# Output bias by the DMA queue instead of GpSimd, and the layer norm's mean and variance by `bn_aggr`

## The chip, the cores and the metric

One NeuronCore of a Trainium2 chip. The metric is the device time of one execution in microseconds. The core has TensorE (matrix products into eight PSUM banks), VectorE, ScalarE, GpSimd, and SyncE, which here only issues DMAs. Each engine runs its own instruction list in order and waits on semaphores. In the profile they are PE, DVE, ACT, POOL and SP.

## The reference

Input x is 8 sequences of 512 tokens with 256 channels, in float32. Two sublayers, each closed by a layer norm without weights:

```
u = x @ W_in + b_in ; short convolution of 3 taps over time
x0, x1, v = split(u, 3) ; v = v * x1
v = causal long convolution of v with a generated filter, + filter_bias
y = (v * x0) @ W_out + b_out
x = layernorm(x + y)                       # eps 1e-5, over 256 channels
probs = softmax(x @ gate.T) ; top 4 of 16 experts, renormalised
x = layernorm(x + sum of the 4 experts' outputs + shared expert)
```

The change lies in the sum x + y (with `b_out`) and in the mean and variance of both layer norms, and in the order of GpSimd's work.

## The kernel before, in words

**Batch stage** (`body(i)` on each engine, i = 0 to 8, one sequence each). The work of three sequences is interleaved: in `body(i)` TensorE does the long convolution and the output projection of batch i (`forward`, `inverse`, `project_out`), the input projection of batch i+1 (`project_u`), and gates, shared expert and slot ranks of batch i-1, whose normalised rows are `x1`. The input projection splits float32 numbers in two parts: `xT_hi` comes by a converting DMA that GpSimd issues (`round_x`, L628), and GpSimd makes `xT_lo = xT - xT_hi` (`rest_x`, L634).

VectorE in `body(i)`: `product` (fold into `V` L1398 and L1399, products L1473 and L1474, and so on) for the long convolution, the short convolution `conv` (L1384) of batch i+1, `logits`, `make_z` (L1391, `z = v * x1`, semaphore `dve_z`), `yx` (L1519), `top` (with `onehot`, L1601), `gated`, `residual` (L1649: r = projection + `xtok`, then the statistics L1402 and `norm_var`, L1409 to L1417), `add_shared`, `norm_scales`, `slots`, `end_rows` (L1660 to L1665).

ScalarE: `copy_even` (a PSUM bank to SBUF for the fold), the normalisation `x1` (L1190), `fill_rows` (L1235: the rows of a token, four copies, into `row`), the short convolution's first tap, `x0_taps`, `copy_zT`, and the root `sd` (L1220). At the end of `body(i)` it takes the root and then does `fill_rows(i-1)` for two of four token groups; `copy_even` of the next body stands behind that.

GpSimd: in a batch the two transfers and adds named above, `add_bias` (L640: `xtok += bout`, 128 x 1024), the four adds of the short convolution of x0 (`add_tap`, `add_newest`, L647 and L652), and sixteen scatters (`scatter`, L718, an indirect DMA of 128 rows each) that send the rows of one sequence to their experts' regions in HBM. `GROUPS` cuts these sixteen into pieces that stand between the other work.

There is one buffer `row` for batches 0 to 6. So `fill_rows(i)` on ScalarE and `end_rows(i)` on VectorE wait until all scatters of the batches before have landed: `scattered >= BATCH_ROWS * i`, with `BATCH_ROWS = 16 * 16`. And there is one `xtok`: SyncE loads it for batch i+1 when the two adds of `residual(i)` are done.

**Tile stage** (`tiles`): 144 tiles of 128 expert rows go through the expert products in turns of two tiles, software pipelined over all engines (`turn`). In its last third `last` sums five partial rows per token (`sum_parts` on VectorE, or `sum_one` on TensorE for the last ones), normalises and stores. Up to batch `TURN_B` = 5 GpSimd takes the power -0.5 of the variance; later ScalarE takes the root. The last sequence is normalised in two halves (`half_var`, `end_sqrt`, `half_end`).

GpSimd's list in `body(i)`, 2 <= i < 6, before:

```
wait pe_x1T ; scatters(i-2) n = 8..14
round_x(i+2)                       # waits pe_u
wait dve_z (batch i+1) ; add_bias(i)
scatter(i-2) n = 15
add_tap, add_newest (twice)        # x0 of batch i+1
wait dve_row (end_rows(i-1)) ; rest_x(i+2)
wait dve_slot, dve_row, act_row ; scatters(i-1) n = 0..7
```

Of the kernel before, what the change touches and what calls it, by code (L numbers as in the profile page):

```python
# [32 lines left out]
I32 = mybir.dt.int32  # L33
# [46 lines left out]
GROUPS = (range(8), range(8, 15), range(15, TT * TOPK))  # L80
# [61 lines left out]
def build(nc, io, out):  # L142
    ctx = ExitStack()
    with ctx:
# [20 lines left out]
        bout = sb("bout", [P, D])  # L165
# [20 lines left out]
        mdiff = sb("mdiff", [P, TT])  # L186
        msum = sb("msum", [P, TT])
# [46 lines left out]
        tab_row = bout[0:1, 0:NTILE].bitcast(I32)  # L234
# [4 lines left out]
        with ExitStack() as half:  # L239
# [67 lines left out]
        ln_bn, ln_mv, ln_var, ln_sd, ln_rstd, ln_nmr = (  # L307
            sem(n) for n in ("ln_bn", "ln_mv", "ln_var", "ln_sd", "ln_rstd", "ln_nmr"))
# [10 lines left out]
        pool_xb, pool_conv, pool_seen, dve_seen = (sem(n) for n in ("pool_xb", "pool_conv", "pool_seen", "dve_seen"))  # L319
# [15 lines left out]
        end_mv, end_var, end_root, end_rstd, end_nmr = (sem(n) for n in ("end_mv", "end_var", "end_root", "end_rstd", "end_nmr"))  # L335
# [5 lines left out]
        ARG_N, TOP_N, SLOT_N, YN = 7, 2 * TT + 4, 4, 6  # L341
        TAB_AT = ((0, 3, 7, 11), (17, 21, 25, 29))
        ZEROED = 9 + UC
# [129 lines left out]
        def _(sp):  # L473
            for dst, name in ((pe, "c_pe"), (fw1, "W1"), (fpar[:, :], "fpar")):
                sp.dma_start(dst, io[name]).then_inc(ld_net, 16)
# [11 lines left out]
            sp.dma_start(xtok[:, :, :], io["x"][0].rearrange("(t p) d -> p t d", p=P)).then_inc(ld_xtok, 16)  # L487
            sp.dma_start(w_out[:, :, :], io["W_out"].rearrange("(c p) n -> p c n", p=P)).then_inc(ld_out, 16)
            sp.dma_start(bout[:, :], io["b_out"].partition_broadcast(P)).then_inc(ld_out, 16)
# [24 lines left out]
            def body(i, q, h):  # L514
# [20 lines left out]
                if has_next(i):  # L535

                    sp.wait_ge(dve_r, 2 * (i + 1))
                    sp.dma_start(xtok[:, :, :], io["x"][i + 1].rearrange("(t p) d -> p t d", p=P)
                                 ).then_inc(ld_xtok, 16)
# [84 lines left out]
        def _(pool):  # L624
# [12 lines left out]
            def add_bias(i):  # L637

                pool.wait_ge(ld_xtok, 16 * (i + 1))
                nc.gpsimd.tensor_tensor(out=xtok[:, :, :], in0=xtok[:, :, :],  # L640
                                        in1=bout[:, :].unsqueeze(1).broadcast_to([P, TT, D]),
                                        op=ALU.add).then_inc(pool_xb, 1)

# [9 lines left out]

            round_x(1)
            pool.wait_ge(dve_z, DC)
# [4 lines left out]
            pool.wait_ge(ld_out, 32)  # L660
            add_bias(0)

            def body(i, q, h):
# [26 lines left out]
                if two_next(i):  # L690
                    if is0(i):
                        pool.wait_ge(ln_nmr, 1)
                    else:
                        pool.wait_ge(dve_row, 3 * i)
                    rest_x(i + 2)
                if not is0(i):

                    pool.wait_ge(dve_slot, SLOT_N * i)
                    pool.wait_ge(dve_row, 3 * i)
# [50 lines left out]
            def last(b, q, h, u):  # L750

                if 0 < b <= TURN_B and u == 0:
                    pool.wait_ge(ln_var, B + b)
# [10 lines left out]
        def _(pe_e):  # L764
# [96 lines left out]
            pe_e.wait_ge(ld_out, 32)  # L861
# [229 lines left out]
        def _(act):  # L1091
# [87 lines left out]
            def body(i, q, h):  # L1179
                if has_this(i):  # L1180
                    copy_even(i, 0, pe_fwd, act_even)
                    if not (is0(i) or is1(i)):
                        fill_rows(i - 2, q, range(2, TT))
# [14 lines left out]
                elif not is0(i):  # L1198
                    copy_x1T(i)
                if not has_this(i):  # L1200
# [103 lines left out]
            def drain_root(b):  # L1304

                act.wait_ge(ln_var, B + b + 1)
                sc.activation(sd[:, :], var[:, :], ACT.Sqrt).then_inc(drain_sd, 1)

            def end_sqrt(half):

                at = slice(half * END_HALF, (half + 1) * END_HALF)
                act.wait_ge(end_var, half + 1)
                sc.activation(sd[:, at], var[:, at], ACT.Sqrt).then_inc(end_root, 1)
# [28 lines left out]
        def _(dve):  # L1342
# [9 lines left out]
            ve.memset(mhalf[:, :], -0.5).then_inc(zeroed, 1)  # L1352
            ve.memset(tab_e[:, :], 0).then_inc(zeroed, 1)
# [50 lines left out]
            def norm_var(n):  # L1404


                even, odd = stats[:, :, 0:3], stats[:, :, 3:6]
                dve.wait_ge(ln_bn, TT * (n + 1))
                ve.tensor_tensor(mdiff[:, :], even[:, :, 1], odd[:, :, 1], ALU.subtract).then_inc(ln_mv, 1)  # L1409
                ve.tensor_tensor(msum[:, :], even[:, :, 1], odd[:, :, 1], ALU.add).then_inc(ln_mv, 1)  # L1410
                ve.tensor_tensor(var[:, :], even[:, :, 2], odd[:, :, 2], ALU.add).then_inc(ln_mv, 1)
                dve.wait_ge(ln_mv, 5 * n + 1)
                ve.tensor_tensor(mdiff[:, :], mdiff[:, :], mdiff[:, :], ALU.mult).then_inc(ln_mv, 1)
                dve.wait_ge(ln_mv, 5 * n + 3)
                ve.tensor_scalar(var[:, :], var[:, :], 1.0 / D, EPS, ALU.mult, ALU.add).then_inc(ln_mv, 1)
                dve.wait_ge(ln_mv, 5 * (n + 1))
                ve.scalar_tensor_tensor(var[:, :], mdiff[:, :], 0.25, var[:, :], ALU.mult, ALU.add).then_inc(ln_var, 1)  # L1417

            def norm_scales(n):
# [4 lines left out]
                ve.scalar_tensor_tensor(nmr[:, :], msum[:, :], -0.5, rstd[:, :], ALU.mult, ALU.mult).then_inc(ln_nmr, 1)  # L1424
# [218 lines left out]
            def residual(i):  # L1643

                after(dve, act_x1, TT * i)
                dve.wait_ge(pool_xb, i + 1)
# [4 lines left out]
                dve.wait_ge(dve_r, 2 * (i + 1))  # L1651
                for t in range(TT):
                    norm_stats(r, t)
                norm_var(i)

            def end_rows(i):

                if row_of(i) is row:
# [3 lines left out]
                ve.tensor_copy(row_of(i)[:, :, :, D + 1].bitcast(I32), dest[:, :].rearrange("p (t k) -> p t k", k=TOPK)  # L1662
                               ).then_inc(dve_row, 1)
                dve.wait_ge(dve_row, 3 * i + 2)
                ve.tensor_scalar(dest[:, :], dest[:, :], L * PARTS, None, ALU.add).then_inc(dve_row, 1)  # L1665
# [102 lines left out]
            def norm_end(b):  # L1768
# [7 lines left out]
                ve.scalar_tensor_tensor(nmr[:, :], msum[:, :], -0.5, rstd[:, :], ALU.mult, ALU.mult).then_inc(ln_nmr, 1)  # L1776

            def half_var(half):

                at, n = slice(half * END_HALF, (half + 1) * END_HALF), 5 * half  # L1780
                even, odd = stats[:, at, 0:3], stats[:, at, 3:6]
                dve.wait_ge(ln_bn, TT * (B + END_B) + TT - 1 + half)
                ve.tensor_tensor(mdiff[:, at], even[:, :, 1], odd[:, :, 1], ALU.subtract).then_inc(end_mv, 1)
                ve.tensor_tensor(msum[:, at], even[:, :, 1], odd[:, :, 1], ALU.add).then_inc(end_mv, 1)
# [87 lines left out]
```

## Time and profile before

| | us |
|---|---|
| median of 3 runs | 638.42 |
| lowest and highest | 638.38, 641.98 |
| the profiled execution, its own time | 642.2 |
| its span, first to last instruction | 640.4 |

In the profiled execution TensorE's mean granted clock is 0.93 of full speed. The profile gives each instruction's start and duration from the span's start; where two rows of one kind are merged, the row says x2 and the duration is that of both. A bracket at the end of a row is the idle time of the engine just before, and what ended it. A wait inside an instruction is not idle time; it is seen only as a duration longer than usual.

### The profile page before, as it was taken

The page shows a single profiled execution, that of the slowest core. Times are in us where ns is not written, and L with a number is a line of the kernel's source. Part 1 is how long each engine was busy: PE and PEld are TensorE (multiplying, and loading weights), DVE is VectorE, ACT ScalarE, POOL GpSimd, SP SyncE. Part 2 cuts the span into 40 slices and gives each one's busy share as a digit, 9 for nine tenths or more (in the row PEclk, how much of TensorE's full clock was granted, in tenths as well). Part 3 has the DMA queues.
Part 4 walks back from the last instruction along what each step waited for, and adds up shares of the span by engine and source line. Part 5 has one row for each costly group of instructions (what it writes and reads, how often), then busy time and mean ns, then how long its engine had stood idle before and what let it go on. Part 6 is the DMA issues. An engine that isn't in the chain of part 4 may idle for free.

```text
span 640.4 us, 11114 instructions
## 1 busy us (share of the span) xinstructions
PE 530.2 (83%) x3164; PEld 453.0 (71%) x3165; DVE 482.5 (75%) x1067; ACT 363.5 (57%) x769; POOL 377.0 (59%) x337
## 2 busy tenths in 40 slices
PE   4996999889898888988664688889989897988755
PEld 2785878677686677775453678888888786987643
DVE  5878799999899999999697453444445777687855
ACT  4635486748486574846082245656565565766653
POOL 0162216778868777885758565655565566466650
PEclk9898999999899999988956799999999998999968
DMA  7449122733324233229728545554557889789976
GB/s 250 131 109 353 33 67 74 244 116 134 111 92 141 91 128 101 96 95 324 236 80 257 177 137 162 151 168 144 164 157 218 292 276 310 239 290 316 338 256 226
DMA packets 72119, 116.58 MB, mean 182 GB/s; under 512 B 10006, under 2 KB 54103, under 8 KB 71770
## 3 DMA queue, kind: packets, MB, share of 16 engines
q1 hardware_dynamic: 42858, 61.86, 32.0%
q0 software_dynamic: 21136, 45.76, 20.9%
q10 hardware_dynamic: 8080, 8.41, 3.7%
q8 instruction: 22, 0.36, 0.3%
q14 instruction: 23, 0.19, 0.1%
HBM read 72.35 MB, written 47.87 MB: 188 GB/s over the span
## 4 chain that ended last, share of the span: by engine, by line
PE 27%; issue 6%; DVE 5%; DMA 4%; ACT 3%; another core or an unknown queue 2%; POOL 2%; SPq 1%; POOLq 0%; ACTq 0%; DVEq 0%
PE bank L992 7%; PE bank L994 6%; PE bank L993 6%; PE bank L1042 4%; DMA xt<-expert_rows 2%; PE bank L1015 2%; ACT xtT_hi L1258 1%; POOL token_parts L744 1%; DVE xtT_lo L1735 1%; PE bank L961 1%; PE bank L1074 1%; DVE w_lo L1568 1%; ACT ty L1269 1%; SPq L562 1%
## 5 line engine op out<-in xcount | busy, mean ns | idle before, releaser
L744 POOL DMA_INDIRECT token_parts<-ty,goes x144 | 142.6, 991 | 96.3 <-issue 30.2
L718 POOL DMA_INDIRECT expert_rows<-row,slot x112 | 132.2, 1180 | 44.3 <-issue 31.6
L992 PE MATMUL bank<-w_hi,xtT_hi 128*128 x288 | 89.8, 312 | 23.5 <-DVE xtT_lo L1735 16.0
L1735 DVE TENSOR_TENSOR xtT_lo<-bank,xtT_hi 128x512 fp32r<-128x512 f32 x72 | 49.5, 689 | 45.0 <-ACT xtT_hi L1258 34.4
L993 PE MATMUL bank<-w_lo,xtT_hi 128*128 x288 | 83.2, 289 | 0.0
L994 PE MATMUL bank<-w_hi,xtT_lo 128*128 x288 | 82.6, 287 | 0.0
L992 PEld LDWEIGHTS bank<-w_hi,xtT_hi 128*128 128x128 f32 x288 | 56.2, 195 | 28.9 <-issue 28.7
L1258 ACT CAST xtT_hi<-bank 128x512 fp32r<-128x512 f32 x72 | 43.0, 597 | 53.1 <-remote 35.9
L1251 ACT ACTIVATE tsl<-bank 128x256 f32<-128x256 f32 x72 | 28.6, 397 | 59.9 <-PE bank L994 32.7
L1269 ACT ACTIVATE ty<-bank,xt 128x256 f32<-128x256 f32 x144 | 62.0, 495 | 0.0
L775 PE MATMUL bank<-zt,mats 128*128 128x256 f32 x256 | 57.6, 382 | 0.0
L1728 DVE TENSOR_TENSOR ta<-bank,tsl 128x256 f32<-128x256 f32 x72 | 30.1, 418 | 35.3 <-ACT tsl L1251 26.6
L993 PEld LDWEIGHTS bank<-w_lo,xtT_hi 128*128 128x128 f32 x288 | 56.5, 196 | 0.2
L994 PEld LDWEIGHTS bank<-w_hi,xtT_lo 128*128 128x128 f32 x288 | 56.5, 196 | 0.0
L992 PE MATMUL bank<-w_hi,taT_hi 128*128 x144 | 48.1, 334 | 5.9 <-issue 3.3
L775 PEld LDWEIGHTS bank<-zt,mats 128*128 128x128 f32 x256 | 47.9, 190 | 7.2 <-DVE slot L1635 1.1
L1042 PE MATMUL bank<-ident,xt 128*128 128x128 f32 x288 | 46.0, 279 | 4.8 <-DMA xt<-expert_rows 2.7
L1135 ACT ACTIVATE up<-bank,chan 128x512 f32<-128x512 f32 x48 | 33.1, 691 | 17.6 <-PE bank L797 14.5
L797 PE MATMUL bank<-xT_hi,w_in_hi 128*128 128x512 f32 x94 | 39.5, 420 | 3.7 <-POOL xT_lo L634 3.7
L1720 DVE TENSOR_TENSOR taT_lo<-bank,taT_hi 128x256 fp32r<-128x256 f32 x72 | 30.2, 419 | 16.0 <-ACT taT_hi L1245 8.1
L994 PE MATMUL bank<-w_hi,taT_lo 128*128 x144 | 41.5, 288 | 0.4 <-issue 0.4
L993 PE MATMUL bank<-w_lo,taT_hi 128*128 x144 | 41.6, 289 | 0.2 <-issue 0.2
(212 smaller groups left out, 1382.9 us busy)
## 6 DMA issues: line engine op xcount, KB each, us to landing
xt<-expert_rows SPq DMA_DIRECT2D x144, 129.0 KB
row<-token_parts SPq DMA_DIRECT2D x21, 640.0 KB
row_last<-token_parts SPq DMA_DIRECT2D x7, 640.0 KB
xT<-in_xT SPq DMA_DIRECT2D x8, 512.0 KB, 4.0
xtok<-in_x SPq DMA_DIRECT2D x8, 512.0 KB, 3.5
w_hi<-in_w POOLq DMA_DIRECT2D x1, 4096.0 KB, 17.0
w_lo<-in_w SPq DMA_DIRECT2D x4, 1024.0 KB, 8.6
xT_hi<-in_xT POOLq DMA_DIRECT2D x7, 512.0 KB, 4.6
```

What stands on the lines that cost most here:

```text
L718: pool.indirect_dma_start(out=rows_d, out_offset=bass.IndirectOffsetOnAxis(ap=slot[q][:, n:n + 1], axis=0), in_=src[:, n // TOPK, n % TOPK ...
L744: pool.indirect_dma_start(out=parts_d, out_offset=bass.IndirectOffsetOnAxis(ap=goes[:, q_ * UNROLL + u:q_ * UNROLL + u + 1].bitcast(U32), ...
L775: mm = te_.matmul(ps[:, part * D:(part + 1) * D], fwd[:, 2 * s + t, part * NF * P + f * P:part * NF * P + (f + 1) * P], src[:, 2 * s + t, ...
L797: mm = te_.matmul(bank[n % 2][:, :], w[:, c, m * P:(m + 1) * P], x[:, c, :], start=(c == 0 and part == 0), stop=(c == DC - 1 and part == 2))
L992: te_.matmul(ps, x_hi, w_hi, start=first, stop=False)
L993: te_.matmul(ps, x_hi, w_lo, start=False, stop=False)
L994: return te_.matmul(ps, x_lo, w_hi, start=False, stop=last)
L1042: mm = te_.transpose(bank[j % 2][:, (a * DC + c) * P:(a * DC + c + 1) * P], xt[:, at, c * P:(c + 1) * P], ident[:, :])
L1135: sc.activation(up[n][:, 2:], bank[n % 2][:, :], ACT.Identity, bias=b_in[:, m:m + 1]).then_inc(act_u, 1)
L1258: sc.copy(xtT_hi[:, v % 2, :, :, :].rearrange("p a c t -> p (a c t)"), bank[v % 2][:, :]).then_inc(t_xhi, 1)
L1269: sc.activation(ty[:, u, :], bank[6 + v % 2][:, n * D:(n + 1) * D], ACT.Identity, scale=xt[:, q_ * UNROLL + u, D:D + 1]).then_inc(t_yc, 1)
L1735: ve.tensor_tensor(xtT_lo[:, v % 2, :, :, :].rearrange("p a c t -> p (a c t)"), bank[v % 2][:, :], xtT_hi[:, v % 2, :, :, :].rearrange("p ...
```

## The change

1. `bout` is gone. SyncE loads the bias, repeated over partitions and token groups, into `xtok` (semaphore `ld_bias`); then GpSimd issues a DMA that adds x onto it (`accum_op`, `add_x`, semaphore `ld_xtok`). `add_bias` is gone.
2. `norm_var` and `half_var` are `bn_aggr` for each token group, into `mv` (mean, variance). Epsilon is the bias of the root on ScalarE, or, for GpSimd's power, one more VectorE add (`sum_var`). In `residual` the statistics of the first half stand before the add of the second.
3. `end_rows` writes the destination with the batch's offset in one instruction; `dest` is no longer advanced.
4. GpSimd's order, the same body as above:

```
add_x(i) ; round_x(i+2)            # waits ld_bias ; pe_u
wait pe_x1T, act_row ; scatters(i-2) n = 8..12
wait dve_z (batch i+1) ; rest_x(i+2)
scatters(i-2) n = 13, 14
add_tap, add_newest (twice)
scatter(i-2) n = 15
wait dve_slot, dve_row, act_row - 2 ; scatters(i-1) n = 0..7
```

5. In the last batch's body ScalarE does `fill_rows(5)` for groups 2 and 3 after `copy_x1T` instead of between the two `copy_even`.

The core of the diff:

```diff
-GROUPS = (range(8), range(8, 15), range(15, TT * TOPK))
+GROUPS = (range(8), range(8, 13), range(13, 15), range(15, TT * TOPK))
...
-            sp.dma_start(xtok[:, :, :], io["x"][0].rearrange("(t p) d -> p t d", p=P)).then_inc(ld_xtok, 16)
+            sp.dma_start(xtok[:, :, :], bias).then_inc(ld_bias, 16)
...
+            def add_x(i):
+
+                pool.wait_ge(ld_bias, 16 * (i + 1))
+                pool.dma_start(xtok[:, :, :], io["x"][bass.ds(i, 1)].rearrange("o (t p) d -> p (o t) d", p=P),
+                               accum_op=ALU.add).then_inc(ld_xtok, 16)
+
             round_x(1)
+            add_x(0)
             pool.wait_ge(dve_z, DC)
...
                 third = not (is0(i) or is1(i))
+                if not is0(i) and has_this(i):
+                    add_x(i)
+                if two_next(i):
+                    round_x(i + 2)
                 if third:
                     pool.wait_ge(pe_x1T, DC * i)
+                    if not (isinstance(i, int) and i >= B):
+                        pool.wait_ge(act_row, TT * (i - 1))
                     scatters(i - 2, q, groups_of(i - 2)[1])
...
-                if two_next(i):
-                    round_x(i + 2)
                 if has_next(i):
                     pool.wait_ge(dve_z, DC * (i + 2))
-                if not is0(i) and has_this(i):
-                    add_bias(i)
+                if two_next(i):
+                    rest_x(i + 2)
                 if third and has_this(i):
                     scatters(i - 2, q, groups_of(i - 2)[2])
...
-                if two_next(i):
-                    if is0(i):
-                        pool.wait_ge(ln_nmr, 1)
-                    else:
-                        pool.wait_ge(dve_row, 3 * i)
-                    rest_x(i + 2)
+                if third and has_this(i):
+                    scatters(i - 2, q, groups_of(i - 2)[3])
...
-                        pool.wait_ge(act_row, TT * i)
+                        pool.wait_ge(act_row, TT * i - 2)
...
-                    if not (is0(i) or is1(i)):
+                    if not (is0(i) or is1(i) or is_end(i)):
                         fill_rows(i - 2, q, range(2, TT))
...
+                if is_end(i):
+                    fill_rows(i - 2, q, range(2, TT))
...
-                    act.wait_ge(ln_var, i + 1)
-                    sc.activation(sd[:, :], var[:, :], ACT.Sqrt).then_inc(ln_sd, 1)
+                    act.wait_ge(ln_mv, TT * (i + 1))
+                    sc.activation(sd[:, :], mv[:, :, 1], ACT.Sqrt, bias=eps[:, :]).then_inc(ln_sd, 1)
...
+                for t in range(TT):
+                    dve.wait_ge(ln_bn, TT * n + t + 1)
+                    ve.bn_aggr(out=mv[:, t, :], in_=stats[:, t, :]).then_inc(ln_mv, 1)
...
-                dve.wait_ge(pool_xb, i + 1)
+                dve.wait_ge(ld_xtok, 16 * (i + 1))
...
-                dve.wait_ge(dve_r, 2 * (i + 1))
-                for t in range(TT):
-                    norm_stats(r, t)
+                    dve.wait_ge(dve_r, 2 * i + a + 1)
+                    for t in range(2 * a, 2 * a + 2):
+                        norm_stats(r, t)
                 norm_var(i)
```

## Rows read from the trace of the kernel before

**Rows 1.** Windows: one batch; busy us of PE, PEld, DVE, ACT, POOL, clock, DMA.
```profile
208.00:245.00 37.00, 32.08 (x170) 26.14 (x169) 36.38 (x73) 23.78 (x36) 28.92 (x24) 1.00 0.33 110
```
**Rows 2.** Timeline of DVE, the fold one batch later; columns start, us, engine, line.
```profile
254.74 0.69 DVE L1398 TENSOR_TENSOR V<-even,bank 128x512 f32<-128x512 f32 x1
```
**Rows 3.** Timeline of all engines, one steady batch.
```profile
201.64 1.28 DVE L1391 TENSOR_TENSOR vc<-vc,x1c 128x512 f32<-128x512 f32 x2
...
205.47 2.98 DVE L1601 TENSOR_TENSOR onehot<-eidx,i 128x256 f32<-128x256 f32 x1
205.79 2.37 POOL L640 TENSOR_TENSOR xtok<-xtok,bout 128x1024 f32<-128x1024 f32 x1
...
208.34 1.01 POOL L718 DMA_INDIRECT expert_rows<-row,slot  x1 [0.18 <-issue]
...
209.37 1.28 POOL L647 TENSOR_TENSOR x<-x,prod 128x512 f32<-128x512 f32 x1
...
212.34 0.73 DVE L1409 TENSOR_TENSOR mdiff<-stats 128x4 f32<-128x4 f32 x1
...
213.13 1.13 POOL L652 TENSOR_TENSOR x<-x,up 128x512 f32<-128x512 f32 x1
...
213.26 1.02 DVE L1415 TENSOR_SCALAR var<-var 128x4 f32<-128x4 f32 x1
...
214.62 1.98 ACT L1235 COPY row<-x 128x1024 f32<-128x1024 f32 x2
...
217.41 0.69 DVE L1398 TENSOR_TENSOR V<-even,bank 128x512 f32<-128x512 f32 x1
217.56 2.37 POOL L634 TENSOR_TENSOR xT_lo<-xT,xT_hi 128x1024 fp32r<-128x1024 f32 x1 [3.30 <-DVE dest L1665]
...
218.73 2.27 DVE L1473 TENSOR_TENSOR prod<-V,spec 128x1024 f32<-128x1024 f32 x1
```
**Rows 4.** Timeline of DVE in the last batch.
```profile
292.62 1.23 DVE L1473 TENSOR_TENSOR prod<-V,spec 128x1024 f32<-128x1024 f32 x1
...
308.88 0.39 DVE L1601 TENSOR_TENSOR onehot<-eidx,i 128x256 f32<-128x256 f32 x1
...
317.26 1.29 DVE L1649 TENSOR_TENSOR r<-bank,xtok 128x512 f32<-128x512 f32 x2 [4.14 <-POOL xtok L640]
...
320.02 0.16 DVE L1409 TENSOR_TENSOR mdiff<-stats 128x4 f32<-128x4 f32 x1
...
320.58 0.16 DVE L1417 SCALAR_TENSOR_TENSOR var<-mdiff,var 128x4 f32<-128x4 f32 x1
```
**Rows 5.** Timelines of PE and of POOL in the last batch.
```profile
311.86 3.72 PE L829 MATMUL bank<-w_out,yx 128*128 128x256 f32 x16 [1.04 <-DVE yx L1519]
...
314.82 2.35 POOL L640 TENSOR_TENSOR xtok<-xtok,bout 128x1024 f32<-128x1024 f32 x1
```
**Rows 6.** Line L628 (`xT_hi`, seven transfers of 512 KB).
```profile
DMA to landing us min/median/max: 4.3/4.6/12.9
```
**Rows 7.** DMA, 210.0 to 210.5 us and 210.5 to 211.0 us; packets, MB, share.
```profile
q0 software_dynamic: 38, 0.09, 51.9%
...
DMA packets 0, 0.00 MB, mean 0 GB/s; under 512 B 0, under 2 KB 0, under 8 KB 0
```
**Rows 8.** Timeline of POOL, first and ninth scatter after `xT_lo`.
```profile
220.07 1.79 POOL L718 DMA_INDIRECT expert_rows<-row,slot  x1
...
233.14 0.96 POOL L718 DMA_INDIRECT expert_rows<-row,slot  x1 [0.30 <-issue]
```
**Rows 9.** Timeline of batch 0's residual.
```profile
65.90 0.69 DVE L1649 TENSOR_TENSOR r<-bank,xtok 128x512 f32<-128x512 f32 x1 [4.23 <-PE bank L829]
...
67.70 0.69 DVE L1649 TENSOR_TENSOR r<-bank,xtok 128x512 f32<-128x512 f32 x1 [1.11 <-PE bank L829]
```
**Rows 10.** Timeline of the tail, ScalarE.
```profile
636.06 0.38 ACTq L1331 DMA_DIRECT2D out_y<-xtok  x1
...
636.49 0.20 ACT L1313 ACTIVATE sd<-var 128x2 f32<-128x2 f32 x1 [0.46 <-DVE var L1791]
```

More of the change, by code:

```diff
@@ L185, in build @@
         var = sb("var", [P, TT])
-        mdiff = sb("mdiff", [P, TT])
-        msum = sb("msum", [P, TT])
+        mv = sb("mv", [P, TT, 2])
+        mean = mv[:, :, 0]
         sd = sb("sd", [P, TT])
@@ L473, in _ @@
         def _(sp):
+            bias = io["b_out"].partition_broadcast(P).unsqueeze(1).broadcast_to([P, TT, D])
             for dst, name in ((pe, "c_pe"), (fw1, "W1"), (fpar[:, :], "fpar")):
@@ L537, in body @@
                     sp.wait_ge(dve_r, 2 * (i + 1))
-                    sp.dma_start(xtok[:, :, :], io["x"][i + 1].rearrange("(t p) d -> p t d", p=P)
-                                 ).then_inc(ld_xtok, 16)
+                    sp.dma_start(xtok[:, :, :], bias).then_inc(ld_bias, 16)
             load_xT(1)
@@ L1304, in drain_root @@
             def drain_root(b):
[L1306 to L1307 removed]
+                act.wait_ge(ln_mv, TT * (B + b + 1))
+                sc.activation(sd[:, :], mv[:, :, 1], ACT.Sqrt, bias=eps[:, :]).then_inc(drain_sd, 1)
             def end_sqrt(half):
                 at = slice(half * END_HALF, (half + 1) * END_HALF)
[L1312 to L1313 removed]
+                act.wait_ge(end_mv, END_HALF * (half + 1))
+                sc.activation(sd[:, at], mv[:, at, 1], ACT.Sqrt, bias=eps[:, :]).then_inc(end_root, 1)
             def end():
@@ L1775, in norm_end @@
                     dve.wait_ge(drain_rstd, b - TURN_B + 1)
-                ve.scalar_tensor_tensor(nmr[:, :], msum[:, :], -0.5, rstd[:, :], ALU.mult, ALU.mult).then_inc(ln_nmr, 1)
+                ve.scalar_tensor_tensor(nmr[:, :], mean, -1.0, rstd[:, :], ALU.mult, ALU.mult).then_inc(ln_nmr, 1)
             def half_var(half):
-                at, n = slice(half * END_HALF, (half + 1) * END_HALF), 5 * half
-                even, odd = stats[:, at, 0:3], stats[:, at, 3:6]
                 dve.wait_ge(ln_bn, TT * (B + END_B) + TT - 1 + half)
-                ve.tensor_tensor(mdiff[:, at], even[:, :, 1], odd[:, :, 1], ALU.subtract).then_inc(end_mv, 1)
-                ve.tensor_tensor(msum[:, at], even[:, :, 1], odd[:, :, 1], ALU.add).then_inc(end_mv, 1)
-                ve.tensor_tensor(var[:, at], even[:, :, 2], odd[:, :, 2], ALU.add).then_inc(end_mv, 1)
-                dve.wait_ge(end_mv, n + 1)
-                ve.tensor_tensor(mdiff[:, at], mdiff[:, at], mdiff[:, at], ALU.mult).then_inc(end_mv, 1)
-                dve.wait_ge(end_mv, n + 3)
-                ve.tensor_scalar(var[:, at], var[:, at], 1.0 / D, EPS, ALU.mult, ALU.add).then_inc(end_mv, 1)
-                dve.wait_ge(end_mv, n + 5)
-                ve.scalar_tensor_tensor(var[:, at], mdiff[:, at], 0.25, var[:, at], ALU.mult, ALU.add).then_inc(end_var, 1)
+                for t in range(half * END_HALF, (half + 1) * END_HALF):
+                    ve.bn_aggr(out=mv[:, t, :], in_=stats[:, t, :]).then_inc(end_mv, 1)
             def half_end(half):
@@ L1804, in last @@
                     norm_var(B + b - 1)
+                    if b <= TURN_B:
+                        dve.wait_ge(ln_mv, TT * (B + b))
+                        ve.tensor_scalar(var[:, :], mv[:, :, 1], EPS, None, ALU.add).then_inc(sum_var, 1)
                 if b and u == 4:
```

53 lines of the change are left out of this document (17 added, 36 removed).

## The prediction

> **What bounds the kernel now.** I read the windows by stage first, for which engine is full; then a timeline of one steady batch on all engines, for what delays it; then the end of the batch stage, its chain of waits and the end of the run. The first 320 us are the eight batches of the attention half, about 37 us each. In a window one batch long VectorE is busy for 36.4 of 37 us [rows 1], and between two batches' first fold (`V`, L1398) 37.33 us pass [rows 2, 3]. I call z the end of `make_z` for the next batch (202.92 in the batch shown: 201.64 + 1.28) and V the start of that fold. Old z to V: 217.41 - 202.92 = 14.5 us [rows 3]; old V to the next z is the rest of 37.33, about 22.8.
>
> Much of that "busy" time is waiting inside an instruction. `onehot` (L1601) takes 2.98 us where batch 7's takes 0.39, and runs beside GpSimd's `xtok` add (L640); `mdiff` (L1409) takes 0.73 where it takes 0.16 alone, beside a convolution add (L647); L1415 takes 1.02 where it takes 0.17, beside GpSimd's L652 (0.17 is its median by line); and the first product (L1473) takes 2.27 instead of 1.23, beside `xT_lo` (L634) [rows 3, 4]. Each ends when the GpSimd instruction ends. So per batch VectorE loses 2.6 + 0.6 + 0.85 + 1.05 = 5.1 us to GpSimd's adds. In the last batch it stands idle 4.14 us because GpSimd comes to the `xtok` add only after fifteen scatters [rows 4, 5]; that is the one GpSimd wait of the stage that is visible as idle time. The chain of waits goes through this add, so it counts in full. From 347 us on the tile stage is another story, with its own chain on TensorE; whatever is gained before it moves it forward as a whole.
>
> **The change, part by part.**
> *Bias add removed (eight times 2.37 us on GpSimd), an accumulating transfer added.* Issuing costs GpSimd about 0.8 us, as `xT_hi`'s does (L628, read by line: 0.70 to 0.91). Its landing is not in this trace. Nearest row: the converting transfer L628 of the same 512 KB, from the same queue, 4.3 to 4.6 us, 12.9 when the 6 MB of expert weights are in the way [rows 6]. I take 4.6 and keep 12.9 as the far end; below 4.3 I see no reason. The bias load takes the place of x's load on SyncE's queue, with the same trigger and size, and has some 15 us before anyone needs it: nothing.
>
> *`xT_lo` moved to right after z.* It stands now where the bias add stood, so that in the middle batches the stall of `onehot` may stay or go; the product's stall (1.05) goes in batches 2 to 6, and 0.8 in batch 1 (2.01 there): -6.05 us in all. GpSimd no longer waits there for the last of `end_rows`.
>
> *The scatters' new order is where the gain is taken back.* After z GpSimd now does: `xT_lo` 2.37, two scatters 0.17 + 1.02 + 0.30 + 1.02, the four convolution adds 214.26 - 209.37 = 4.9, a gap of 0.17, and only then scatter 15, at z + 10.0. Before, that last scatter was issued at z + 5.4 (208.34) [rows 3]. A scatter's last packets lie in the half microsecond that begins 1.66 us after its start, and none in the next [rows 7]: with its semaphore about 2.2 us, so z + 12.2. ScalarE's `fill_rows(i-1)` and VectorE's `end_rows(i-1)` wait for exactly this (`scattered` >= 256(i-1), one buffer `row`), and queued behind the two row copies on ScalarE is `copy_even`, without which VectorE can't fold. From the start of the row copies to V are 217.41 - 214.62 = 2.79 us [rows 3]. New V: z + 15.0, against z + 14.5. All stalls before it on VectorE (4.0 us) become idle time. So the four middle batches (3 to 6; z to V was 14.5 to 14.8 there) pay +0.45 each: +1.8 us. With the product's stall gone the period is about 36.7 instead of 37.3.
>
> Does GpSimd keep up? Rows 0 and 1 are full at z + 14.2; eight scatters take 13.1 us (233.14 - 220.07) [rows 8], to z + 27.4; two issues 1.6; five scatters 6.6: z + 35.7, 1 us before the next z. `xT_hi` lands after the accumulating transfer in the same queue: z + 27.4 + 4.6 + about 3.6 = 35.6, again 1 us early.
>
> *Mean and variance.* Six dependent small instructions take 0.72 us (L1409 start to L1417 end) [rows 4]. Four `bn_aggr`: between 4 x 0.08 (the spacing of small independent instructions) and 4 x 0.42 (a whole `bn_stats`, read by line); I take 0.1 each, as they read six elements: 0.4, so -0.3, bounds -0.4 to +1.0. Together with one instruction less in `end_rows` (0.2) it is -0.5 in batch 2's z to V, where VectorE is the path and no scatter gates yet; in batches 3 to 6 it is hidden by the scatter gate. The residual split in halves fills the 1.11 us wait for TensorE in batch 0 [rows 9] with two statistics: with the aggregation -1.1 us.
>
> *The last batches.* In batch 6's body there is no `xT_lo`, so scatter 15 goes at z + 7.6 and lands at z + 9.8; VectorE gets rid of its stalls, but ScalarE's copies put V at z + 12.5 (9.8 + 2.79) against 13.8 (291.30 - 277.48 in the same timeline): -1.3. In batch 7 ScalarE normalises before filling rows 2 and 3, which brings the gates and `logits` some 0.2 us forward; the accumulating transfer is issued before eight scatters instead of the add behind them, about 302 us, and lands by 307, 5 us before its use. Then `residual` is bound by TensorE: project_out begins at 311.86 [rows 5] (in the times of before, now about 310.4) and is half done 1.9 us later, done after 3.7; second half of r at 314.1 instead of 317.9, two statistics behind it instead of four, aggregation: another -3.5. What is late next is TensorE here, nothing of GpSimd.
>
> *The tail.* The last variance is ready 0.5 us sooner, but ScalarE issues the first half's store until 636.44 and takes the root at 636.49 [rows 10]: nothing. In the sums of the tile stage the chain doesn't touch these instructions: nothing.
>
> **Sum** against the profiled execution (642.2, span 640.4): -1.1 - 0.8 - 0.5 - 5.25 + 1.8 - 1.3 - 3.5 = -10.65 us, 631.5. The median of the runs shown is 638.42; the profiled one is near their slowest. In proportion, 638.42 x 631.5 / 642.2 = 627.8; I say 628.
>
> **Rivals.**
> *The gate and the small costs eat more.* Landing 2.9 instead of 2.2 us (+0.7 in four batches), `bn_aggr` at 0.42 (+1.25 in three places), adds that now run beside the slot instructions. For it: GpSimd has only 1 us of slack, and every unit it is late is a unit of period. Against: VectorE has 4 us of slack before V. -10.65 + 2.8 + 3.8 = -4: 634.4.
> *The add of the last batch is late all the same*, because 4 MB of w_lo cross it: loses up to 3.5: 631.5. Against: 5 us of margin.
> *Slower: the accumulating transfer holds `xT_hi`.* Place: GpSimd's queue; `rest_x(i+2)` right after z waits for `xT_hi`, which is queued behind it, and behind `rest_x` stand the scatters, the adds and the gate. It decides from a landing of 5.7 us (4.6 plus the margin of 1.1); each us above costs one in each of four batches. Even at 8.4 us, over 1% slower from about 10; at 12.9: +28.8 - 10.65 = +18, 656. For it: nothing in this trace accumulates, and both ends stand on one queue. Against: L628's landings, seven with a median of 4.6 [rows 6].
> A rule speaks for this rival. The Trainium skill ("Collectives: The Full Stack", The bandwidth ceiling) says that an add in a DMA needs two source reads and that the read side then sets a pace half that of a copy. No run here shows it; an estimate by that page, with the whole of L628's landing doubled to 9.2 us, would be +14 - 10.65 = +3.4, 641.7, and with only its data time doubled no change of the forecast.
> *Better:* scatters speed up where VectorE idles (1.02 instead of 1.4 us) and the last batch gains more: 622.
>
> **Chances.** Forecast 0.50 (624 to 631.5), better 0.08, gate and small costs 0.20, late add 0.06, slow transfer 0.16, of which 0.10 slower by over 1% and the rest near even. About 1% is what a measurement of this kernel can tell from no change (the runs shown spread over 0.6%). Faster 0.66, same 0.23, slower 0.11. Range 621 to 641.
>
> **What would show it.** V to V 36.7 us; L1473 at 1.23 throughout; ScalarE's row copies starting about 12.2 us after z on a DMA's landing, VectorE idle before `end_rows` or V; no wait for GpSimd before r in batch 7, its statistics ending near 310; tile stage unchanged in length. Wrong if `xT_lo` starts later than z (the transfer), if the periods fall to 33 us (the gate isn't there), or if the tile stage changes its length by more than 2 us.

## The result, and the profile after

The changed kernel takes 657.05 us (median of ten runs, 655.59 to 660.43), the kernel before 639.36 (ten runs, 635.69 to 643.48): 1.0279 times as long, 95% interval 1.0249 to 1.0308. The forecast was 628, with a range of 621 to 641. The profiled execution took 656.23 us, its span is 654.4. The ratios in this document leave out executions more than 1.5% above the fastest of their kernel; the medians in us are of all.

I read the profile after in the order in which the prediction had named its signs: the times from z to V and from V to z, then what stands at the end of each. z and V are taken from the timeline of VectorE as before (end of the two `vc` instructions; start of the first fold). All in us:

| stretch | before | after | forecast |
|---|---|---|---|
| V to next z, batches 1 / 2 to 6 | 22.47 / 22.74 | 21.69 / 21.69 | 21.7 / 21.7 |
| z to V, batch 1 | 11.08 | 9.77 | 10.0 |
| batch 2 | 11.50 | 11.05 | 11.0 |
| batch 3 | 14.52 | 21.25 | 15.0 |
| batch 4 / 5 / 6 | 14.78 / 14.49 / 14.59 | 18.02 / 17.53 / 19.36 | 15.0 |
| batch 7 | 13.82 | 22.52 | 12.5 |
| last V to the end of the last `r` | 27.25 | 27.19 | 23.8 |
| from there to the end of the span | 321.85 | 318.85 | as before |

Everything that the change removes has gone, nearly to a tenth. All of the loss is in z to V of five batches. (z of batch 1 comes 1.64 us earlier, but so does the first fold of the run, at 37.41 instead of 39.04; between the two lie 21.30 us now and 21.31 before. That part is the start of the run, not the change.) Timeline of the changed kernel, all engines, from the z of batch 4 (165.86) to its V; columns are start, duration, engine, line, and in brackets the idle time before with what ended it:

```profile
164.58 1.28 DVE L1392 TENSOR_TENSOR vc<-vc,x1c 128x512 f32<-128x512 f32 x2
...
166.12 2.37 POOL L634 TENSOR_TENSOR xT_lo<-xT,xT_hi 128x1024 fp32r<-128x1024 f32 x1
...
169.41 0.40 DVE L1594 TENSOR_TENSOR onehot<-eidx,i 128x256 f32<-128x256 f32 x1
...
173.02 0.37 SPq L539 DMA_DIRECT2D xtok<-in_b_out  x1
...
173.70 0.36 DVE L1410 BATCH_NORM_AGGREGATE mv<-stats 128x2 f32<-128x6 f32 x4
...
174.70 1.09 POOL L645 TENSOR_TENSOR x<-x,up 128x512 f32<-128x512 f32 x1
...
175.94 0.98 POOL L716 DMA_INDIRECT expert_rows<-row,slot  x1 [0.15 <-issue]
...
181.27 1.05 ACT L1235 COPY row<-x 128x1024 f32<-128x1024 f32 x1 [6.88 <-DMA expert_rows<-row,slot]
181.27 0.19 DVE L1653 TENSOR_TENSOR row<-m,rden 128x16 f32<-128x16 f32 x1 [4.21 <-DMA expert_rows<-row,slot]
...
183.88 0.69 DVE L1399 TENSOR_TENSOR V<-even,bank 128x512 f32<-128x512 f32 x1 [2.34 <-ACT even L1169]
...
185.20 1.23 DVE L1466 TENSOR_TENSOR prod<-V,spec 128x1024 f32<-128x1024 f32 x1
```

Against [rows 3]: `onehot` takes 0.40 instead of 2.98, the product 1.23 instead of 2.27, and the variance is one group of 0.36. The last scatter is issued at z + 10.1 (175.94; forecast z + 10.0), and it holds ScalarE and VectorE together, as the forecast said. But its landing is there only at 181.27, 5.3 us later instead of 2.2. From the row copies to V are 2.61 us (2.79 before). So V comes at z + 18.0 instead of z + 15.0.

VectorE is no longer full. The window one batch long, same columns as [rows 1], shows it busy for 32.1 of 39 us instead of 36.4 of 37:

```profile
184.00:223.00 39.00, 33.43 (x169) 27.36 (x169) 32.10 (x69) 24.00 (x37) 27.98 (x23) 0.96 0.43 114
```

The view of waits from 60 to 350 us (total us, number, longest) names the same transfer for both engines, and one other:

```profile
ACT row L1235 <- DMA expert_rows<-row,slot: 43.8, 5, 11.2
...
DVE row L1653 <- DMA expert_rows<-row,slot: 30.7, 5, 8.9
POOL xT_lo L634 <- DMA xT_hi<-in_xT: 15.3, 2, 9.2
```

Five waits of the first kind, in batches 3 to 7. Of the two for `xT_hi`, the one of 9.2 us is in batch 1 and ends 0.5 us after z. The chain that ended last has them too: `expert_rows` stands in it as GpSimd's work (10%) and as a DMA (5%).

Why does it land late? The DMA view of the changed kernel, from just after the start of the bias load's packets (40 of them come before) to the row copies, and then the microsecond in which the scatter's first packets appear (for its packets before, [rows 7]):

```profile
DMA packets 536, 0.62 MB, mean 95 GB/s; under 512 B 32, under 2 KB 504, under 8 KB 536
## 3 DMA queue, kind: packets, MB, share of 16 engines
q1 hardware_dynamic: 488, 0.48, 40.7%
q0 software_dynamic: 48, 0.13, 5.1%
```
```profile
DMA packets 100, 0.14 MB, mean 136 GB/s; under 512 B 13, under 2 KB 85, under 8 KB 100
## 3 DMA queue, kind: packets, MB, share of 16 engines
q1 hardware_dynamic: 80, 0.07, 28.2%
q0 software_dynamic: 20, 0.06, 15.3%
```

(The first is 174.5 to 181.0, the second 179.0 to 180.0.) The half megabyte of bias (SyncE's queue, q1; issued at 173.02) needs nearly the whole 6.5 us, in which all queues together move 95 GB/s, and the 48 packets of the scatter (q0), issued in the middle of it, come out only at its end: 20 of them from 179 to 180 and 28 from 180 to 181. This load reads one row of 1 KB, `b_out`, 512 times. In the batch after, the load goes at the same place and the scatter (215.88) holds the row copies until 220.49, 4.6 us. My theory was therefore: the gate is as forecast, and the bias load, whose cost I had put at nothing, lengthens the scatter's landing.

Batch 7 shows the same with more in the way. Timeline, all engines, z at 285.84:

```profile
293.17 0.37 SPq L539 DMA_DIRECT2D xtok<-in_b_out  x1
...
293.44 0.98 POOL L716 DMA_INDIRECT expert_rows<-row,slot  x1 [0.15 <-issue]
293.65 12.66 SPq L528 DMA_DIRECT2D w_lo<-in_w  x4
...
305.75 1.05 ACT L1235 COPY row<-x 128x1024 f32<-128x1024 f32 x1 [11.21 <-DMA expert_rows<-row,slot]
```

The scatter is issued at z + 7.6, where the forecast has it, and takes 12.3 us, with the bias load ahead of it and 4 MB of expert weights behind. In batch 3 another wait comes first. Timeline of SyncE's queue and GpSimd, z at 122.92:

```profile
113.74 1.41 POOL L650 DMA_DIRECT2D xtok<-in_x  x1
114.09 1.13 SPq L520 DMA_DIRECT2D expert_rows<-in_c_pad  x1
...
114.56 1.35 POOL L628 DMA_DIRECT2D xT_hi<-in_xT  x1
...
129.24 2.35 POOL L634 TENSOR_TENSOR xT_lo<-xT,xT_hi 128x1024 fp32r<-128x1024 f32 x1 [6.10 <-DMA xT_hi<-in_xT]
```

`xT_lo` starts 6.3 us after z. The slow rival had exactly this wait, but in one batch only, in which 2 MB of padding rows are issued between the two transfers. In every other batch `xT_lo` starts 0.1 to 0.5 us after z.

### The profile page after: what moved, and what is told of

It is laid out like the page before. It is cut to its first block, busy times and chain, and to the rows that moved or that the text cites. A ratio compares the mean times of both kernels' runs of the same rounds, so it can differ in the third digit from the quotient of the medians.

```text
span 654.4 us, 11071 instructions
## 1 busy us (share of the span) xinstructions
PE 533.2 (81%) x3164; PEld 457.1 (70%) x3165; DVE 453.9 (69%) x1027; ACT 364.0 (56%) x769; POOL 369.5 (56%) x337
## 4 chain that ended last, share of the span: by engine, by line
PE 39%; POOL 16%; issue 11%; DMA 11%; DVE 11%; ACT 7%; another core or an unknown queue 3%; SPq 1%; ACTq 1%; POOLq 0%; DVEq 0%
POOL expert_rows L716 10%; PE bank L990 7%; PE bank L992 6%; PE bank L991 6%; DMA expert_rows<-row,slot 5%; PE bank L1040 4%; PE bank L773 3%; PE bank L795 2%; DMA xT_hi<-in_xT 2%; POOL x L640 2%; PE bank L1013 2%; ACT xtT_hi L1258 2%; PE bank L947 2%; POOL x L645 2%
## 5 line engine op out<-in xcount | busy, mean ns | idle before, releaser
L795 PE MATMUL bank<-xT_hi,w_in_hi 128*128 128x512 f32 x94 | 43.4, 461 | 26.5 <-ACT up L1133 26.5
L1235 ACT COPY row<-x 128x1024 f32<-128x1024 f32 x28 | 28.0, 1044 | 43.8 <-DMA expert_rows<-row,slot 43.8
L1719 DVE TENSOR_TENSOR ta<-bank,tsl 128x256 f32<-128x256 f32 x72 | 30.1, 418 | 25.1 <-issue 12.9
L1133 ACT ACTIVATE up<-bank,chan 128x512 f32<-128x512 f32 x48 | 32.6, 687 | 20.5 <-PE bank L795 17.3
L795 PEld LDWEIGHTS bank<-xT_hi,w_in_hi 128*128 128x128 f32 x94 | 19.9, 212 | 33.0 <-ACT up L1133 29.0
## 6 DMA issues: line engine op xcount, KB each, us to landing
w_lo<-in_w SPq DMA_DIRECT2D x4, 1024.0 KB, 15.2
```

Of the source, the lines that this page charges most:

```text
L795: mm = te_.matmul(bank[n % 2][:, :], w[:, c, m * P:(m + 1) * P], x[:, c, :], start=(c == 0 and part == 0), stop=(c == DC - 1 and part == 2))
L1133: sc.activation(up[n][:, 2:], bank[n % 2][:, :], ACT.Identity, bias=b_in[:, m:m + 1]).then_inc(act_u, 1)
```

## The experiments

Eleven kernels, in three lots, the kernel before beside each. Ratios are to the kernel before of the same lot (639.16, 638.58 and 639.93 us), with 95% intervals.

**The source of the load.** The bias load reads x instead, 512 different rows:

```diff
-            bias = io["b_out"].partition_broadcast(P).unsqueeze(1).broadcast_to([P, TT, D])
+            bias = io["x"][0].rearrange("(t p) d -> p t d", p=P)
```

> The load of the bias reads 512 different rows of x instead of one row of b_out 512 times (so the sum gets the first sequence's x in place of the bias); sizes, order and waits stay. Theory A (many reads of one row are slow, and the last scatter waits behind them on the DMA engines): that load takes 3.4 us instead of 8, the last scatter lands 2.2 us after its issue instead of 5.3, z to V falls from 17.5 to 15.1 us in batches 4 to 6, and the whole by 9 to 14 us, to about 646. Theory B (the place of the last scatter behind the adds is the cost, whatever is loaded): z to V stays, 655 to 658. Theory C (the accumulating transfer holds the queue): 655 to 658.

644.48 us, 1.0089 [1.0050, 1.0127], as theory A expected. Timeline of this kernel, batch 4 (z 165.19), and its DMA view for 174.5 to 181.0:

```profile
172.94 0.37 SPq L539 DMA_DIRECT2D xtok<-in_x  x1
...
175.87 0.98 POOL L716 DMA_INDIRECT expert_rows<-row,slot  x1 [0.15 <-issue]
...
178.38 1.99 ACT L1235 COPY row<-x 128x1024 f32<-128x1024 f32 x2 [4.07 <-DMA expert_rows<-row,slot]
```
```profile
q1 hardware_dynamic: 476, 0.47, 20.5%
```

Load and scatter are issued at the same times as in the changed kernel, to a tenth. The same 0.5 MB takes half the engines' time (20.5% instead of 40.7% of the same 6.5 us), it is through before 176 (all 476 packets lie in 174.5 to 176.0, at 314 GB/s), and the scatter lands in 2.5 us instead of 5.3. Packets of the load are as many and as large as before; only the rows that they read differ. What holds the scatter inside the DMA engines is not shown: in most of the 6.5 us they are busy for about 40% only. z to V in batches 4 to 7: 15.8, 15.5, 15.3, 17.1. This is about 12 us of the loss (0.019 of the time before), shown by one line.

**The gate.** Scatter 15 goes with 13 and 14, ahead of the four adds:

```diff
-GROUPS = (range(8), range(8, 13), range(13, 15), range(15, TT * TOPK))
+GROUPS = (range(8), range(8, 13), range(13, TT * TOPK), ())
```

> Scatter 15 goes out with 13 and 14, before the four convolution adds, 4.9 us earlier; all else stays. Theory B: ScalarE's row copies no longer wait for a landing in batches 3 to 6, and the last scatter leaves before the 4 MB of w_lo; z to V falls to about 12.5 us, the whole to 625 to 632. Theory A gives the same here, since this scatter leaves ahead of the slow load; if it did not, 650. Theory C: xT_lo stays late by what the accumulating transfer holds it, 655.

625.69 us, 0.9793 [0.9756, 0.9830], as expected. Timeline of this kernel, batch 5 (z 200.46):

```profile
205.83 0.96 POOL L716 DMA_INDIRECT expert_rows<-row,slot  x1 [0.30 <-issue]
...
206.62 0.37 SPq L539 DMA_DIRECT2D xtok<-in_b_out  x1
...
208.72 2.00 ACT L1235 COPY row<-x 128x1024 f32<-128x1024 f32 x2 [0.73 <-DMA expert_rows<-row,slot]
...
211.76 0.68 DVE L1399 TENSOR_TENSOR V<-even,bank 128x512 f32<-128x512 f32 x1
```

The slow load is still there, but now the scatter is issued before it (and is as good as landed when ScalarE arrives: 0.73 us of wait). z to V is 11.3 to 12.1 in batches 4 to 6 and 10.6 in batch 7, bound by VectorE's own instructions; V comes with no wait ahead of it in batches 4 to 6, and 0.55 us for TensorE in batch 7. That is 31 us from one scatter of sixteen. Batch 3 keeps its 19.3: that one is `xT_hi`'s.

**The weights behind the scatter.** Before the four loads of `w_lo`, SyncE waits for the last batch's scatters: `sp.wait_ge(scattered, BATCH_ROWS * 5)`.

> SyncE waits for the landing of batch 4's last scatter before it issues the four loads of w_lo. If these 4 MB are what makes that scatter land 12.3 us after its issue, then z to V of batch 7 falls from 22.5 us to about 15 and the whole by 6 to 8 us, to 650. If the slow load of the bias alone does it, 22.5 falls to no less than 18, and the whole by 0 to 4 us.

653.33 us, 1.0235 [1.0185, 1.0286]; this interval overlaps the changed kernel's, and the reading rests on the trace. z to V of batch 7 falls from 22.5 to 18.4. So of its 10.0 us over the forecast the weights make 4.1, not all. With the load from x's rows and the weights where they are it is 17.1 (above), 5.4 less. If the two effects add, load and weights account for 9.5 of the 10.0. No run takes both away at once with the gate in place, and with the bias from SBUF (below) this stretch is 14.7, 7.9 less by the source alone; so how the 10.0 split is not settled.

**No accumulation.** The transfer of x overwrites instead of adding, the line `accum_op=ALU.add` left out:

> The transfer of x overwrites the bias instead of adding to it (so the bias is left out of the sum); same size, queue and place. Theory C (the second read that adding needs makes it slow): xT_lo of batches 2 and 3 starts up to 6 us earlier, the whole falls by 6 to 18 us. Theories A and B: batch 2 gains at most 2 us, batches 4 to 6 nothing, 654 to 657.

654.47 us, 1.0249 [1.0209, 1.0288], against 1.0279 of the changed kernel: the two intervals overlap. In the trace `xT_lo` of batch 3 (z at 121.32) starts 3.3 us after z instead of 6.3, in the other batches as before:

```profile
124.63 2.36 POOL L634 TENSOR_TENSOR xT_lo<-xT,xT_hi 128x1024 fp32r<-128x1024 f32 x1 [4.07 <-DMA xT_hi<-in_xT]
```

The accumulation's price is 3.0 us where 2 MB lie between. In batches 4 to 6 `xT_lo` does not wait for the DMA in either kernel, so a later landing there would not show. The accumulation also costs GpSimd at the issue: a median of 1.43 us with `accum_op`, 0.80 without. The rival of a slow accumulating transfer falls as the main cause.

**The bias from SBUF.** The bias is loaded once into `bout`, and the per-batch load copies it from there by DMA:

```diff
-            bias = io["b_out"].partition_broadcast(P).unsqueeze(1).broadcast_to([P, TT, D])
+            bias = bout[:, :].unsqueeze(1).broadcast_to([P, TT, D])
```

> The bias lies in SBUF once per partition and is copied from there into the four token groups by a DMA, so nothing reads one row of HBM 512 times; the sum is complete and the order is the change's. Theory A (the repeated HBM row): like the run that read x, z to V 15.5 us in batches 4 to 6, 641 to 647 in all. If it were the mere presence of a second transfer, 653 to 658.

640.01 us, 1.0025 [1.0001, 1.0049], 1 us below what theory A expected. The scatter of batch 4 is issued at 175.24 and lands at 177.70 (2.5 us), z to V in batches 4 to 7 is 15.8, 15.7, 15.8, 14.7. This is the kernel that I had in effect predicted: a load that costs nothing. It still isn't faster. Batch 3 keeps its wait for `xT_hi` (z to V 20.95), and in batches 4 to 6 the gate comes later than z + 10.0. Timeline of GpSimd in this kernel, batch 4 (z 164.54):

```profile
164.09 1.29 POOL L720 DMA_INDIRECT expert_rows<-row,slot  x1 [0.30 <-issue]
165.41 2.38 POOL L638 TENSOR_TENSOR xT_lo<-xT,xT_hi 128x1024 fp32r<-128x1024 f32 x1
```

GpSimd is still at its scatters when z is there, so `xT_lo` starts 0.9 us after z and scatter 15 goes at z + 10.7. Its last batch also shows what my last term was about, timeline of this kernel:

```profile
304.24 1.43 POOL L654 DMA_DIRECT2D xtok<-in_x  x1
...
310.63 3.72 PE L831 MATMUL bank<-w_out,yx 128*128 128x256 f32 x16 [0.93 <-DVE yx L1516]
...
312.76 0.69 DVE L1646 TENSOR_TENSOR r<-bank,xtok 128x512 f32<-128x512 f32 x1 [0.97 <-PE bank L831]
...
314.39 0.69 DVE L1646 TENSOR_TENSOR r<-bank,xtok 128x512 f32<-128x512 f32 x1
```

The first half of `r` starts 2.1 us after TensorE does, the second when it is done, and from the last V to the end of `r` are 23.55 us instead of 27.25.

**One part alone: the norm.** Aggregation, halves of the residual and the shorter `end_rows`; order, loads and GpSimd's add as before the change:

```diff
-GROUPS = (range(8), range(8, 13), range(13, 15), range(15, TT * TOPK))
+GROUPS = (range(8), range(8, 15), range(15, TT * TOPK))
...
+                nc.gpsimd.tensor_tensor(out=xtok[:, :, :], in0=xtok[:, :, :],
+                                        in1=bout[:, :].unsqueeze(1).broadcast_to([P, TT, D]),
+                                        op=ALU.add).then_inc(ld_xtok, 1)
```

> The change's aggregation, residual in halves and shorter end_rows alone; x is loaded, the bias is added on GpSimd, and the old order of GpSimd and ScalarE stands. The prediction's terms: 0.5 us in each z to V where VectorE is the path, 1.1 in batch 0; but two of the small instructions that are gone were those that waited inside for GpSimd's adds (1.4 us a batch), so z to V may fall from 14.5 to 12.6 us. First reading: 635 to 638 (-0.1 to -0.6%). Second: 628 to 632, about 1.9 us in each of six batches.

629.89 us, 0.9847 [0.9809, 0.9885], as the second reading expected. z to V in batches 3 to 7: 12.6, 12.8, 14.7, 13.4, 12.0, against [rows 3]'s 14.5. Timeline of this kernel, batch 4:

```profile
164.87 2.62 DVE L1595 TENSOR_TENSOR onehot<-eidx,i 128x256 f32<-128x256 f32 x1
...
171.38 0.36 DVE L1411 BATCH_NORM_AGGREGATE mv<-stats 128x2 f32<-128x6 f32 x4
```

`onehot` still stalls beside the add. Gone with the six small instructions are the stalls of L1409 and L1415, which had waited for GpSimd's adds; the four aggregations take 0.36 here as in the changed kernel.

**The same with the transfer.** Bias from SBUF and x added by the transfer at the body's start, old order of the scatters and of `xT_lo`.

> The norm part, and the bias by transfer (its copy from SBUF, x added by the accumulating DMA issued at the start of the body), with the old order: xT_lo behind end_rows, scatter 15 ahead of the adds. If the transfer is sound and the order is what costs, there is no wait for the last scatter, onehot's stall is gone and the wait of the last batch too: 620 to 628. If the transfer itself costs (theory C), 635 or more.

624.31 us, 0.9768 [0.9726, 0.9810]. As expected. The transfer in the add's place is worth about 5 us more (0.0079 of the time before; the two intervals just touch). So the aggregation and the transfer are both gains, and what costs is the new order and the source of the bias.

**Both cures together.** Bias from SBUF and scatter 15 with 13 and 14, new order otherwise.

> The change with both repairs: bias from SBUF and scatter 15 ahead of the adds. The scatter leaves before the load of the bias is issued, so theories A and B together expect little beyond the 625.7 of the scatter alone: 621 to 626, z to V 11.3 us in batches 4 to 6, and xT_lo still 4 to 6.5 us late in the one batch that shares the DMA engines with the 2 MB of padding rows.

620.87 us, 0.9732 [0.9690, 0.9775], 0.1 us below the expected range. z to V: 17.0 in batch 3, then 11.6, 11.3, 11.4, 10.6. Timeline of GpSimd, batch 3, z at 120.57:

```profile
127.29 2.36 POOL L638 TENSOR_TENSOR xT_lo<-xT,xT_hi 128x1024 fp32r<-128x1024 f32 x1 [6.48 <-DMA xT_hi<-in_xT]
```

Against the bias from SBUF with the gate (1.0025) scatter 15 alone makes 18.7 us.

**The new order with GpSimd's add.** x is loaded again, and GpSimd adds the bias where the changed kernel issues the transfer, at the body's start.

> The change's order and norm, but x is loaded as before and the bias is added on GpSimd, at the place where the change issues the accumulating transfer. No slow load and no second transfer ahead of xT_hi; scatter 15 still behind the adds. GpSimd's list grows by 2.37 - 1.4 = 1 us a batch. If the place of the scatter costs by itself, z to V in batches 4 to 6 is 15.0 to 15.8 us as with the bias in SBUF, against 12.6 with the old order; 636 to 643 in all, some 8 us above the norm part alone (629.9). If only the transfers cost, 626 to 630.

655.47 us, 1.0260 [1.0201, 1.0319]. No bias load and no accumulation, and yet as slow as the changed kernel. z to V is 15.2 in each of batches 4 to 6, as with a quick load and GpSimd on time; the rest is on the other side, V to z 24.2 instead of 21.7. Timeline of this kernel:

```profile
198.25 3.67 DVE L1491 TENSOR_TENSOR Y<-Y,prod 128x1024 f32<-128x1024 f32 x1
198.47 2.35 POOL L651 TENSOR_TENSOR xtok<-xtok,bout 128x1024 f32<-128x1024 f32 x1
...
201.95 1.23 DVE L1493 TENSOR_TENSOR Y<-Y,prod 128x1024 f32<-128x1024 f32 x1
```

The add at that place stands beside a sum of two SBUF tiles, which takes 3.67 us instead of 1.23. The expectation (636 to 643) had no price for this and missed by 12 us.

**The same with scatter 15 ahead.**

> As the last, with scatter 15 ahead of the adds. This leaves the transfer as the only difference from the run with both repairs (620.9): z to V about 11.4, no long wait for xT_hi beside the padding rows since one transfer less is queued (2 to 4 us instead of 6.7), but 1 us more on GpSimd per batch, which has little slack at a period of 33 us: 618 to 626.

637.56 us, 0.9995 [0.9959, 1.0031], 12 us above the expected 618 to 626, by the same stall from V to z. z to V is 13.0, 13.2 and 12.1 in batches 4 to 6, where 11.4 were expected. The gate's worth is 17 us here too (1.0260 to 0.9995). Beside both cures together (0.9732), which differ from it only in how x and the bias come together, the transfer instead of the add is worth 16.7 us at this place, most of it from V to z (24.2 against 21.7 us).

**The padding rows earlier.** Both cures, and the 2 MB of padding rows issued one body earlier, behind that body's load:

```diff
-                if isinstance(i, int) and i == 2:
-
-                    sp.dma_start(rows_d[E * REGION:, :].bitcast(I32), io["c_pad"][E * P:, :]).then_inc(ld_dump, 16)
...
+                if isinstance(i, int) and i == 1:
+                    sp.dma_start(rows_d[E * REGION:, :].bitcast(I32), io["c_pad"][E * P:, :]).then_inc(ld_dump, 16)
```

> Both repairs, and the 2 MB of padding rows are written one body earlier, where no xT_hi is on its way. If these 2 MB are what makes xT_lo 6.7 us late in one batch, that batch's z to V falls from 17.0 to about 11.3 and the whole by 5 to 6 us, to 614 to 616. If the accumulating transfer is what makes it late, nothing or 1 us.

615.95 us, 0.9653 [0.9611, 0.9695], as expected, and the fastest of all. Timeline of GpSimd, batch 3, z at 121.81:

```profile
122.33 2.36 POOL L637 TENSOR_TENSOR xT_lo<-xT,xT_hi 128x1024 fp32r<-128x1024 f32 x1 [0.29 <-issue]
```

It starts 0.5 us after z instead of 6.7, and z to V of batch 3 is 11.5 instead of 17.0. The gain in the median, 4.9 us, is the size of that one wait; the two intervals just touch.

## Why the prediction was wrong

The sum was -10.65 us, to 631.5 us for the profiled execution; it took 656.23. Term by term, from the table:

- *Batch 0's residual, aggregation* (-1.1): z to V of batch 1, in which they lie, is 1.3 shorter. This is no proof of the term: in the kernels with scatter 15 first, with the weights behind it and without accumulation, whose work in this stretch is the changed kernel's but for the accumulation in the last, it measured 10.9, 8.65 and 8.65. A further -1.6 is the earlier start of the first fold, which isn't the change.
- *The product's stall* (-0.8 and -5.25): -0.8 and -5.2. Right, and by the named mechanism.
- *Batch 2* (-0.5): -0.45. Right.
- *The gate* (+1.8 for batches 3 to 6): its place, its time (z + 10.0) and who stands behind it were right; it measured +17.8. **This is the step that failed, and in batches 4 to 6 by one number: "with its semaphore about 2.2 us" for the scatter's landing.** [rows 7] had been read where no load crossed the scatter: before, x's load is issued at 210.89 in that batch, when the scatter of 208.34 has sent its last packet; now the load goes 2.9 us ahead of the scatter (173.02 and 175.94). Measured were 5.3 us in batch 4, 4.6 in batch 5 and 6.7 in batch 6 (issued 254.86, row copies 261.54); with a quick load 2.5. Under it lies the sentence that the bias load has the "same trigger and size" and costs "nothing": trigger and size are the same, but the source is one row, and with it the load takes twice the engines' time and goes on for about 6.5 us instead of 2. I had asked of that load only who needs its data, not what else is sent while it runs. That makes about 9.9 us in batches 4 to 6. With a quick load 1.6 us (x's rows) and 2.3 us (SBUF) of them stay. There "z + 35.7, 1 us before the next z" failed too: GpSimd reaches `xT_lo` 0.9 us after z. The forecast put 1.6 us for the two issues; with `accum_op` one of them alone takes 1.43. How much of GpSimd's lateness this makes was not measured apart.
- In batch 3 the gate is late because `xT_lo` is. "*the accumulating transfer holds `xT_hi`*" had the place right and the size nearly (decides from a landing of 5.7 us), but took it for every batch or none; the 2 MB of padding rows issued at the same moment weren't in the argument. 6.3 us over the forecast; z to V is 2.5 us less there without the accumulation, and 5.5 less, in the kernel with both cures, once the padding rows are elsewhere.
- *Batch 7* (-1.3): +8.7. The same step; the landing of 2.2 measured 12.3, and holding the weights back took 4.1 us from z to V. The prediction saw these weights (in the rival of the late add) and didn't set them beside the scatter.
- *The residual of the last batch* (-3.5): -0.1. With the bias from SBUF it is -3.7 in one kernel, so the mechanism is there; with scatter 15 ahead as well it is -0.3, so the source of the bias isn't what decides it. In the changed kernel `r` starts 4.4 us after TensorE, when both halves are done, 12.3 us after the accumulating transfer is issued. The rival "late add" said just this price, 3.5 us, and gave it 6 in 100. That the transfer is what `r` waits for is argued from the times: the view names TensorE, whose first half had long been done. Three other kernels support it. With the load from x's rows and with the weights behind, the view names no engine of this core for this wait, and `r` starts 12.3 us after the issue as well; without accumulation 11.3 us, so it isn't the accumulation either. Why the transfer takes so long there stays open. The changed kernel, and then the one with the load from x's rows (issue at 306.75):

```profile
321.19 1.43 POOL L650 DMA_DIRECT2D xtok<-in_x  x1
...
329.11 3.72 PE L827 MATMUL bank<-w_out,yx 128*128 128x256 f32 x16 [1.11 <-DVE yx L1512]
...
333.49 0.69 DVE L1642 TENSOR_TENSOR r<-bank,xtok 128x512 f32<-128x512 f32 x1 [3.14 <-PE bank L827]
```
```profile
319.05 0.69 DVE L1642 TENSOR_TENSOR r<-bank,xtok 128x512 f32<-128x512 f32 x1 [1.70 <-remote]
```

- *The tile stage* ("as a whole"): 3.0 us shorter in the profiled execution. In the variants it measured 318.9 to 322.2, with no order by what was changed in them; this stays open.

Together: -1.6 - 1.3 - 0.8 - 5.2 - 0.45 + 17.8 + 8.7 - 0.1 - 3.0 = +14.0, the difference of the two spans.

Of the rivals, "gate and small costs" had the landing as its first doubt, but looked no further than 2.9 us; the span from 4.3 to 12.9 that [rows 6] shows for another transfer of the same queue was held against the accumulating transfer and not against the scatter, where each us counts in five batches.

A second miss goes deeper than a size. Even with a load that costs nothing the change is no gain (1.0025, where the forecast said 0.984), while the norm alone is 0.9847 and norm with transfer in the old order 0.9768. The forecast wrote off VectorE's four us of slack under the gate as "idle time". It was right to do so, and right that the stalls in front had stood where nothing else would have been done; but the diff as a whole thus spent on scatter 15 what its other parts had earned: 18.7 us, behind a tuple of ranges, more than any other part that was tested with the quick load. The prediction has all the numbers for this (z + 10.0 against z + 5.4) and reads them as "+0.45 each".

## What to carry to other kernels

When a transfer replaces another "of the same size", ask what it reads, and which small transfer that somebody waits for is issued while it runs: a queue's landing time belongs to a moment, and has to be read at the moment at which it will be used. When an edit moves the last item of a group behind other work, price the move against the schedule in which nothing gates, not only against the old one, whose slack was filled with stalls that the same edit removes. And test the parts of a change apart: here two parts gained 2.3% together, and the new order with the load's source took back five.

## What the hardware showed that I had not expected

- A load of 0.5 MB as 512 reads of one HBM row of 1 KB went at 95 GB/s (all queues together), 40.7% of the engines' time in 6.5 us; from 512 different rows 20.5% of the same window, and its packets went at 314 GB/s. From an SBUF tile it was as quick: 347 GB/s in the microsecond from 174.0, and the scatter behind it landed in 2.5 us. A 48-packet scatter issued in the middle of the slow load came out at its end.
- An accumulating transfer of 512 KB from GpSimd's queue made the next transfer of that queue 3.0 us later, with 2 MB of another queue beside both, than an overwriting one of the same size. Its issue took GpSimd 1.43 us, the overwriting one's 0.80.
- Four aggregations of 128x6 take 0.36 us, less than one `bn_stats` of 128x256 (0.43). The small instructions in their place had stalled beside GpSimd's adds for up to 0.85 us [rows 3]; the aggregations take 0.36 beside such an add too (173.70 beside 173.34).
- `Y<-Y,prod` beside GpSimd's add took 3.67 us instead of 1.23, a loss of 2.44, the length of the add (2.35), while `r<-bank,xtok`, with one operand in PSUM, kept its 0.67 in the changed kernel beside GpSimd's `x<-x,up` (172.32 beside 172.30). The Trainium skill ("SBUF — State Buffer", Who interferes with whom) says that a VectorE instruction with two SBUF inputs contends with a GpSimd instruction that reads SBUF, and that one with a single SBUF input, outside of its two-port modes, does not. The trace agrees with both halves.
